# The feed-forward activations of a fused transformer kernel laid token-major instead of channel-tile-major

### What is the reference?

```python
def act_quant(x):
    scale = 127.0 / jnp.clip(jnp.max(jnp.abs(x), axis=-1, keepdims=True), 1e-05)
    return jnp.clip(jnp.round(x * scale), -128, 127) / scale
...
h = bit_linear(x, w1)                                     # 256 -> 1024 channels
h = depthwise_conv1d(h.transpose(0, 2, 1), conv_w, conv_b)  # 3 taps along the tokens
h = h.transpose(0, 2, 1)
h = jax.nn.silu(h)
return bit_linear(h, w2)                                  # act_quant over 1024 channels, then 1024 -> 256
```

### Which lines change?

`u`, `th` and `g8` are laid out with the token first and the channel tile last, `[T, MH]` in place of `[MH, T]`. One channel tile of `u` is then 330 floats that lie 32 bytes apart; the four channel tiles of a token lie side by side. `gq`, which TensorE reads, keeps its layout, so `conv_g` reads `g8` in the order of `gq`: one byte in every eight. No instruction is added or left out, and waits, banks and schedule stay.

```diff
@@ -261,10 +261,10 @@
         shared = sb("shared", [128, (LOADS + 2) * PATCH * IMG])
         raw, at = carve(shared, 0, LROWS, [LOADS, PATCH * IMG])
         srt, at = carve(shared, at, LROWS, [2, GRID, PATCH * PATCH])
-        u, at = carve(shared, 0, 128, [MH, T])
-        th, at = carve(shared, at, 128, [HALFC, T])
+        u, at = carve(shared, 0, 128, [T, MH])
+        th, at = carve(shared, at, 128, [T, HALFC])
         gm, at = carve(shared, at, 128, [3, T])
-        g8, at = carve(shared, at, 128, [MH, T], I8)
+        g8, at = carve(shared, at, 128, [T, MH], I8)
         gq, at = carve(shared, at, 128, [MH, T], BF16)
         xn2, at = carve(shared, at, TT, [NT, D])
         diag, at = carve(shared, at, TT, [T])
@@ -683,7 +683,7 @@
                 act.wait_ge(up_done, MH * n + m + 1)
                 if n:
                     act.wait_ge(g_scaled, NP * (n - 1) + m // HALFC + 1)
-                nc.scalar.activation(u[:, m, :], up_bank(n, m)[:, 0:T], ACT.Identity, bias=cb[:, m:m + 1],
+                nc.scalar.activation(u[:, :, m], up_bank(n, m)[:, 0:T], ACT.Identity, bias=cb[:, m:m + 1],
                                      scale=cw[:, m, 1:2]).then_inc(mid_tap, 1)
 
             def tanh(n, p):
@@ -691,14 +691,14 @@
                 act.wait_ge(conv_done, MH * n + HALFC * (p + 1))
                 if n or p:
                     act.wait_ge(silued, NP * n + p)
-                nc.scalar.activation(th[:, :, :], u[:, ms, :], ACT.Tanh, scale=0.5).then_inc(tanhed, 1)
+                nc.scalar.activation(th[:, :, :], u[:, :, ms], ACT.Tanh, scale=0.5).then_inc(tanhed, 1)
 
             def conv_g(n, p):
                 ms = slice(HALFC * p, HALFC * (p + 1))
                 act.wait_ge(g_scaled, NP * n + p + 1)
                 if n:
                     act.wait_ge(down_done, NT * n)
-                nc.scalar.copy(gq[:, ms, :], g8[:, ms, :]).then_inc(g_kept, 1)
+                nc.scalar.copy(gq[:, ms, :], g8[:, :, ms].rearrange("p t m -> p m t")).then_inc(g_kept, 1)
 
             def keep_ternary(s):
                 act.wait_ge(w_turned, s + 1)
@@ -936,7 +936,7 @@
 
             def taps(n, m):
                 z_v = up_bank(n, m)[:, 0:T].rearrange("p (b s) -> p b s", b=2)
-                u_v = u[:, m, :].rearrange("p (b s) -> p b s", b=2)
+                u_v = u[:, :, m].rearrange("p (b s) -> p b s", b=2)
                 dve.wait_ge(mid_tap, MH * n + m + 1)
                 nc.vector.scalar_tensor_tensor(out=u_v[:, :, 1:SEQ], in0=z_v[:, :, 0:S1], scalar=cw[:, m, 0:1],
                                                in1=u_v[:, :, 1:SEQ], op0=ALU.mult, op1=ALU.add).then_inc(left_tap, 1)
@@ -948,7 +948,7 @@
 
                 ms = slice(HALFC * p, HALFC * (p + 1))
                 dve.wait_ge(tanhed, NP * n + p + 1)
-                nc.vector.scalar_tensor_tensor(out=u[:, ms, :], in0=th[:, :, :], scalar=1.0, in1=u[:, ms, :],
+                nc.vector.scalar_tensor_tensor(out=u[:, :, ms], in0=th[:, :, :], scalar=1.0, in1=u[:, :, ms],
                                                op0=ALU.add, op1=ALU.mult).then_inc(silued, 1)
 
             def max_g(n, p):
@@ -956,7 +956,7 @@
                 dve.wait_ge(silued, NP * n + p + 1)
                 if n and p == 0:
                     dve.wait_ge(max_turned, n)
-                nc.vector.tensor_reduce(gm[:, p, :], u[:, ms, :].rearrange("p m t -> p t m"), axis=AX.X,
+                nc.vector.tensor_reduce(gm[:, p, :], u[:, :, ms], axis=AX.X,
                                         op=ALU.max, apply_absolute_value=True).then_inc(part_maxed, 1)
                 if p:
                     dve.wait_ge(part_maxed, NP * (n + 1))
@@ -986,8 +986,8 @@
                 dve.wait_ge(scale_spread, n + 1)
                 if n:
                     dve.wait_ge(g_kept, NP * (n - 1) + p + 1)
-                nc.vector.tensor_tensor(g8[:, ms, :], u[:, ms, :],
-                                        xs_bank(n, 1)[:, 0:T].unsqueeze(1).to_broadcast([128, HALFC, T]),
+                nc.vector.tensor_tensor(g8[:, :, ms], u[:, :, ms],
+                                        xs_bank(n, 1)[:, 0:T].unsqueeze(2).to_broadcast([128, T, HALFC]),
                                         ALU.mult).then_inc(g_scaled, 1)
 
             def add_ffn(n, t):
```

### What did one profiled run look like?

One profiled execution on the slowest core, in us unless ns is written; L12 is line 12 of the kernel. 1 busy time (PEld: TensorE's weight loads), 2 busy tenths in 40 slices (PEclk: granted clock), 3 DMA queues, 4 the chain that ended last, 5 costly groups with the idle time before them and its releaser, 6 DMA issues.

```text
span 517.4 us, 8276 instructions
## 1 busy us (share of the span) xinstructions
PE 388.6 (75%) x2920; PEld 293.7 (57%) x2920; DVE 326.6 (63%) x644; ACT 259.0 (50%) x507; POOL 200.4 (39%) x244
## 2 busy tenths in 40 slices
PE   2366799697997799689879988997699689635514
PEld 1134657465674577467657755775478467424403
DVE  1145203764379758866874788578847974876862
ACT  2034125556494667368635863586459355512411
POOL 3230354359427842683376337534840032000000
PEclk9777799899699999999987998899999759956756
DMA  8631015000000010000000000100010001000000
GB/s 226 164 74 25 9 26 172 9 10 14 0 2 15 7 27 6 13 7 25 9 15 10 18 8 14 27 2 9 14 28 1 1 0 28 2 0 13 13 0 26
DMA packets 17786, 13.85 MB, mean 27 GB/s; under 512 B 10109, under 2 KB 16698, under 8 KB 17747
## 3 DMA queue, kind: packets, MB, share of 16 engines
q1 hardware_dynamic: 16852, 12.18, 9.1%
q10 hardware_dynamic: 895, 1.16, 0.9%
HBM read 7.91 MB, written 2.70 MB: 21 GB/s over the span
## 4 chain that ended last, share of the span: by engine, by line
PE 40%; DVE 28%; issue 14%; ACT 7%; DMA 3%; POOL 3%; SPq 3%; ACTq 0%; POOLq 0%; DVEq 0%
DVE shared L959 6%; PE bank L1283 5%; DVE shared L951 4%; PE bank L1177 4%; PE bank L1209 4%; PE bank L1236 3%; PE bank L1128 3%; DVE shared L941 3%; PE bank L1174 3%; PE bank L1079 3%; PE bank L1195 3%; PE bank L1185 3%; SPq L456 2%; DVE mx L864 2%; DVE shared L944 2%
## 5 line engine op out<-in xcount | busy, mean ns | idle before, releaser
L864 DVE TENSOR_REDUCE mx<-bank 120x4 fp32r<-120x376 f32 x88 | 47.9, 544 | 56.5 <-PE bank L1177 56.2
L492 POOL TENSOR_TENSOR rs<-ve,half_neg 110x3 f32<-110x3 f32 x16 | 14.0, 874 | 146.2 <-DVE ve L892 76.6
L642 ACT ACTIVATE pr<-bank 120x376 f32<-120x376 f32 x88 | 42.6, 484 | 39.8 <-PE bank L1185 39.0
L650 ACT COPY pT<-bank 94x480 f32<-94x480 f32 x88 | 48.8, 554 | 25.0 <-PE bank L1195 24.5
L517 POOL TENSOR_TENSOR rc<-qk,cst 110x320 f32<-110x320 f32 x22 | 23.9, 1087 | 94.7 <-ACT qk L618 94.4
L1177 PE MATMUL bank<-kbd,q_hl 128*120 128x376 f32 x176 | 60.4, 426 | 0.0
L1195 PE MATMUL bank<-cst,pr 120*94 120x120 f32 x352 | 54.7, 281 | 0.7 <-ACT pr L642 0.2
L1185 PE MATMUL bank<-mx,neg_id 120*120 120x376 f32 x88 | 41.5, 472 | 17.3 <-DVE mx L864 17.3
L941 DVE SCALAR_TENSOR_TENSOR shared<-bank,conv,shared 128x328 f32<-128x328 f32 x64 | 35.5, 554 | 21.8 <-ACT shared L686 21.7
L1209 PE MATMUL bank<-pT,vw 94*32 94x120 f32 x704 | 40.4, 304 | 10.3 <-ACT pT L650 10.3
L1195 PEld LDWEIGHTS bank<-cst,pr 120*94 120x94 f32 x352 | 41.4, 133 | 11.0 <-issue 5.1
(11 more groups left out here) (117 smaller groups left out, 847.5 us busy)
## 6 DMA issues: line engine op xcount, KB each, us to landing
out<-h SPq DMA_DIRECT2D x8, 330.0 KB
wn<-in_w SPq DMA_DIRECT2D x2, 1024.0 KB, 7.3
shared<-in_x SPq DMA_DIRECT2D x4, 432.0 KB
vw<-qk SPq DMA_DIRECT2D x40, 23.5 KB
h<-in_txt SPq DMA_DIRECT2D x1, 770.0 KB
wlT<-in_lin SPq DMA_DIRECT2D x1, 768.0 KB, 7.4
h<-tokp SPq DMA_DIRECT2D x14, 36.0 KB
h<-in_txt SPq DMA_DIRECT2D x1, 448.0 KB
```

The lines of the kernel that those rows point to most:

```text
L650: nc.scalar.copy(pT[:, g % 3, :], PT_BANK[0:KW, 0:HKV * QP]).then_inc(p_kept, 1)
L864: nc.vector.tensor_reduce(mx[:, g % 4, :].bitcast(F32R), S_BANKS[g % 2][0:QP, 0:HKV * KW].rearrange("p (k c) -> p k c", k=HKV), axis=AX.X, ...
```

### What were the times without the change?

| | |
|---|---|
| time, median of 2 runs | 521.4 us (519.56 to 523.23) |
| the profiled execution's own time | 519.57 us |
| its span | 517.4 us |
| TensorE matmul busy | 388.6 us (75%) |
| VectorE (DVE) busy | 326.6 us (63%), 644 instructions |
| ScalarE (ACT) busy | 259.0 us (50%), 507 instructions |
| GpSimd (POOL) busy | 200.4 us (39%) |
| mean granted TensorE clock | 0.877 of full speed |

### What was predicted before the run?

The prediction took a loop of TensorE filling a bank, ScalarE's middle tap and VectorE's two taps to hold the changed stretch, VectorE work following. Sum: 521 - 11 (maximum) + 18 (taps) + 1 (ScalarE) = 529, taken as 528 us; range 511 to 542.

### Faster or slower?

Slower: a run takes 2.6% more time than it did.

The changed kernel takes 535.57 us (median of 11 runs, 534.32 to 538.1) against 522.87 us before (10 runs, 518.35 to 524.8). The ratio is 1.026, 95% interval 1.0226 to 1.0294: slower by about 13 us. The profiled execution took 538.38 us with a span of 536.2 us, so it lies at the upper end of its kernel's runs, and that of before (519.57 us) at the lower end; the 18.8 us between the two spans are more than the kernels differ by.

The account below looks back on a forecast made before the run.

Parts of the forecast that it names:

- The direction: Whole kernel: slower, 521 to 528 us; chances faster by over 2% 0.14, slower by over 2% 0.40.
- a gain at the maximum: VectorE's maximum over four channel tiles: about 1.5 us instead of 2418 ns, 14.5 us in all, about 11 reaching the end.
- a larger loss at the taps: VectorE's two taps: 555 to about 780 ns each, 128 times, 29 us in all; 60%, 18 us, reaching the end.
- a change within 2%: Whole kernel: time within 2% of before, chance 0.46.
- The rival: At the taps: the PSUM operand hides their stride, only the maximum's 11 us gain stays, 510 us; no separate chance given.
- ScalarE's write: ScalarE's strided write of the middle tap: adds about 1 us.
- The int8 copy: Copy of int8 values, elements 8 bytes apart: such strides cost little, so charged nothing.

### Why was the prediction wrong?

**The main cause.** VectorE's two taps now read and write floats 32 bytes apart. One took 845 ns in place of 554 and the other 822 in place of 560, 35.3 us more over the 128. With the quicker maximum and contiguous taps the kernel took 504.24 us, with the quicker maximum and strided taps (ScalarE still writing contiguously) 532.55 us: 28.3 us, of which the slower int8 copy can hold 2.0. That is more than the maximum gave back, 523.09 to 504.24 us.

**The direction, and luck in the size.** I forecast slower, 528 us in a range of 511 to 542, from a gain at the maximum and a larger loss at the taps, and held a change within 2% for likeliest. Both were there and had these signs. The time was 535.57 us, and the rise about 13 us (2.6%), twice the 6.6 forecast. That it lies no further off is luck: the gain was put 8 us too low and the taps' cost 10 us too low, and the two errors mostly cancelled. By the medians the sum was 523.1 - 18.9 + 28.3 + 3.0 = 535.5 us. These are the steps from one measured kernel to the next, so that they add up tests nothing, and the last step is between two chips.

**The maximum: length right, share too small.** Reading side by side it was to take about 1.5 us and took 1.52. I let three quarters reach the end, 11 us, because the chain of waits gave the maximum that part of its busy time. Alone it gave 18.9 us by the medians (17 by the ratio, interval 13 to 21). From the start of `low_x`, the step of VectorE on which the first `up` of a pair waits, to the joint maximum over all eight channel tiles, a pair went from 28.5 to 26.7 us, the 1.8 us by which its two maxima had become shorter. Over one profiled execution these stretches lost 15.0 us, where the maxima had become 14.3 us shorter. (That the medians give 18.9, more than the 14.3, is within that interval; the spans of the two profiled executions differ by 15.6.) The share of one chain in one execution was not the share that a shorter instruction gives back.

**The taps: the step that failed most.** I charged 225 ns a tap from the maximum's excess per element, and let 60% through, 18 us. The stride cost 262 to 291 ns, and 28.3 us came out. Of these, 21.0 lie in the stretches from `low_x` to the joint maximum, 58% of the 36.0 us by which the taps of that kernel were longer; there the share was near mine and the price of a tap too low. Another 6.2 us lie in the stretches between, from the joint maximum to the next pair's `low_x`, which hold no tap and which I had not priced; their cause stays open (below). In the loop of the changed kernel TensorE waited 10.3 us for the right tap to free a bank where it had waited 2.2. Mere occupation of VectorE costs as well: to the kernel with the quicker maximum (504.24 us) 0.59 us of VectorE work without use was added for each channel tile. Behind the tap that frees the bank it made 525.65 us, between the two taps 540.08 us (both on another chip), so 21.4 and 35.8 us more. I had asked only how much of the taps stood on the chain, not what VectorE's other work in the stretch would wait for.

**The rival fell.** It was that the PSUM operand hides the stride, with 510 us. The taps have that operand and cost more an element for the stride than the maximum, which has none: 0.80 to 0.89 ns (floats 32 bytes apart) against 0.68 (1320 bytes apart).

**ScalarE's write, priced at 1 us.** It rose from 628 to 964 ns, 64 times. With contiguous taps it cost 8.1 us; on top of strided taps about 3 us by the medians, between two chips. I had no duration for it in the sum, though this write stands between TensorE's fill and the taps. In the stretch from `low_x` to the joint maximum it added 1.0 us a pair, beside 2.2 for the taps, and 26.7 + 2.2 + 1.0 gives the changed kernel's 29.9 us. The int8 copy, charged nothing, became 2.0 us longer in all.

**What stays open: the stretch between.** The spans of the two profiled executions differ by 18.8 us, the medians by 13. From `low_x` to the joint maximum the eight pairs took 218.2 us before and 230.0 after: 11.8 more, as -15.0 for the maximum, +21.0 for the taps (with the copy's 2 us partly outside) and +5.8 for ScalarE's write. In the seven stretches between it was 9.2 more: 143.2 us before, 144.2 with the maximum alone, 150.4 with the strided taps and 152.3 with all of the change. Such a stretch does nearly the same work in every kernel. At a mean granted TensorE clock of 0.90 it took 21.1 to 21.3 us with the maximum alone, with the strided taps and with all of the change, so at that clock the new layout itself adds about 0.2 us. Longer ones went with a lower clock, 23.2 to 23.3 us at 0.81 with the strided taps, but the mean is not the whole account: 19.7 us before at 1.00 and 19.9 with the maximum alone at 0.91, 22.5 before at 0.82 and 24.4 after at 0.85. Over all seven the mean was 0.855 before, 0.852 with the maximum alone, 0.821 with the strided taps and 0.838 after. Whether the longer taps bring the slower stretches about, and how, was not tried.

### What carries over to other kernels?

A layout that makes one reduction contiguous makes every writer of that tensor strided: list all instructions that touch it with their counts before pricing the one that gains. Here 16 reductions gained 0.89 us each, while 128 taps lost 0.28 and 64 activations 0.34. When an instruction sits between the fill of a PSUM bank and its release, price both the time that it holds the bank and the time that it holds its in-order engine; a chain's share of busy time bounded neither here.

### What did the runs show of the hardware?

- One strided side costs the taps, a VectorE operation on two tensors, nearly all that the stride costs: read alone 832 ns, write alone 823, both 822 to 854, none 554 to 560, for 328 to 330 floats 32 bytes apart. The Trainium skill, "Vector Engine (DVE) Microarchitecture Reference", section "Measured stream behaviour on trn2", says that a port streams at full rate only over runs of two or more adjacent 4-byte words that start on an 8-byte boundary, and that read and write penalties only partly add. The traces agree, and here the second side adds at most 22 ns. The same section of the Trainium skill states 1.73 ns an element for one source that hops 4 KiB at every element against 1.054 contiguous, 0.68 more; the maximum over channel tiles 1320 bytes apart paid (2418 - 1524) / 1320 = 0.68 ns more.
- ScalarE pays for a strided write too: 336 ns over 330 floats 32 bytes apart, 1.02 ns an element, more than the 0.80 to 0.89 ns of VectorE's taps.
- For ScalarE, reading one int8 in eight was nearly free: 127 ns over 1320 elements, 0.10 ns each. The Trainium skill, "SBUF — State Buffer", section "Door 1: The DMA port swizzle", says that SBUF has 16-byte lines and that at least two hits on a line are wanted for full bandwidth; two of these bytes lie in each line, and the small price agrees with it, though no run changed the number of hits alone. The four-float runs of `u` that tanh, product and rescale now read agree as well: 1304, 1529 and 1526 ns, before 1306, 1529 and 1526.
- The stretch between the joint maximum and the next pair took 19.7 us at a granted TensorE clock of 1.00 (2.4 GHz) and 22.5 at a mean of 0.82 (part of it at 1.2 GHz) within one execution of the kernel before, and up to 24.4 us at 0.85 after. Executions of the unchanged kernel took 516.72 to 525.61 us on two chips: the six with a mean granted clock of 0.874 or more took up to 520.73 us, the fourteen with 0.872 or less 522.34 us or more. Two profiles that differ by 18.8 us belonged to kernels that differ by 13.
